# AdaLN block with attention and routed experts on one core: GpSimd's value scaling set in front of the routing of each step

**Profiler page.** The page is one execution under the profiler, slowest core; times in us unless marked ns, Lnnn a source line. Parts: engine busy times, 40 slices in busy tenths (PEclk is TensorE's granted clock), DMA queues, the critical chain, the costliest instruction groups (busy, mean ns, idle before and its releaser), DMA issues.

```text
span 1674.3 us, 43720 instructions
## 1 busy us (share of the span) xinstructions
PE 1463.9 (87%) x11021; PEld 1230.9 (74%) x11022; DVE 1090.5 (65%) x5097; ACT 978.0 (58%) x3360; POOL 1124.0 (67%) x2635
## 2 busy tenths in 40 slices
PE   6999899898898989888988985079999999999998
PEld 5787677677677767767767774068888888888887
DVE  4777677677666667767767764346666666666665
ACT  4997687677777777777777774023333333333333
POOL 3667877877787877787787786745555555555554
PEclk9999999899889988999999997579999999999999
DMA  8310010010010101001001001111111111111110
GB/s 197 90 42 20 22 36 19 20 36 19 19 29 27 19 20 37 19 20 37 19 20 37 15 19 25 13 31 38 33 28 33 32 36 34 30 33 36 37 34 8
DMA packets 76330, 55.22 MB, mean 33 GB/s; under 512 B 32735, under 2 KB 69954, under 8 KB 76224
## 3 DMA queue, kind: packets, MB, share of 16 engines
q1 hardware_dynamic: 65120, 35.75, 8.5%
q0 software_dynamic: 11104, 18.44, 4.0%
HBM read 37.00 MB, written 19.03 MB: 33 GB/s over the span
## 4 chain that ended last, share of the span: by engine, by line
PE 36%; POOL 31%; issue 21%; DVE 4%; ACT 4%; POOLq 2%; DMA 1%; DVEq 0%; SPq 0%
PE bank L809 10%; PE bank L435 7%; PE bank L437 6%; PE bank L436 6%; POOL vn L1205 5%; PE bank L797 5%; ACT s_sb L1570 2%; POOL token_ids L650 2%; DVE s_sb L1689 2%; POOL first L587 2%; POOL spare L408 1%; POOL in_order L586 1%; POOL above L583 1%; POOL rstd L459 1%; POOL hmul L463 1%
## 5 line engine op out<-in xcount | busy, mean ns | idle before, releaser
L1570 ACT ACTIVATE s_sb<-s_sb,smin 128x256 f32<-128x256 f32 (+1 forms) x1024 | 454.3, 454 | 158.5 <-DVE smin L1689 157.3
L1689 DVE CUSTOM_DVE_ANT_0 s_sb<-bank,causal 128x256 f32<-128x256 f32 (+1 forms) x1024 | 295.4, 353 | 54.5 <-issue 44.5
L1415 PE MATMUL bank<-s_sb,vn 128*64 128x256 f32 (+1 forms) x2048 | 221.4, 360 | 41.1 <-POOL vn L1205 41.1
L1205 POOL TENSOR_TENSOR vn<-v_sb,rz 128x256 f32<-128x256 f32 x256 | 157.7, 616 | 134.8 <-DVE rz L1680 130.7
L865 ACT ACTIVATE act_sb<-bank 128x512 f32<-128x512 f32 x138 | 82.7, 599 | 256.9 <-PE bank L437 256.9
L408 POOL TENSOR_TENSOR spare<-ones 128x1 f32<-128x1 f32 x420 | 100.8, 240 | 196.1 <-DVE y_sb L939 183.4
L1400 PE MATMUL bank<-qk_sb 64*128 64x256 f32 (+1 forms) x2048 | 220.5, 358 | 2.8 <-DVE v_sb L1671 2.2
L1415 PEld LDWEIGHTS bank<-s_sb,vn 128*64 128x64 f32 x2048 | 138.0, 148 | 108.6 <-POOL vn L1205 37.8
L1400 PEld LDWEIGHTS bank<-qk_sb 64*128 64x128 f32 x2048 | 180.5, 203 | 43.9 <-issue 26.2
L435 PE MATMUL bank<-wgu_hi,hT_hi 128*128 (+1 forms) x483 | 183.6, 380 | 25.2 <-issue 22.2
L1570 ACT ACTIVATION_READ_ACCUMULATOR s_sb<-s_sb,smin 128x1 f32 x1024 | 203.0, 198 | 0.0
(11 more groups left out here) (244 smaller groups left out, 3627.5 us busy)
## 6 DMA issues: line engine op xcount, KB each, us to landing
mod_bc<-mod_table SPq DMA_DIRECT2D x32, 192.0 KB, 3.0
mod_bc<-mod_rows SPq DMA_DIRECT2D x32, 128.0 KB
token_rows<-hrow SPq DMA_DIRECT2D x32, 128.0 KB
token_rows<-x_all SPq DMA_DIRECT2D x32, 128.0 KB
token_rows<-mod_bc SPq DMA_DIRECT2D x32, 128.0 KB
stage<-in_L_attn_W_qkv_dram SPq DMA_DIRECT2D x1, 1536.0 KB, 8.3
token_rows<-cw SPq DMA_DIRECT2D x32, 48.0 KB
ids_sb<-token_ids,place_sb POOLq DMA_INDIRECT x72, 2.7
```

The costliest lines, as they stand in the source:

```text
L1205: pool.tensor_tensor(vn[:, j % 4].rearrange("p k (h d) -> p k h d", d=DH), v_sb[:, :, j * P:(j + 1) * P].rearrange("p k (h d) -> p k h d", ...
L1415: ins = pe.matmul(pZ[h * DH:(h + 1) * DH, p * S + k * P:p * S + S], vn[:, j % 4, k, h * DH:(h + 1) * DH], src[:, 0:S] if k == 0 else src[: ...
L1570: ins = act.activation(s_sb[:, n, cols], s_sb[:, n, cols], ACT.Exp, bias=smin[:, n, k:k + 1], scale=-1.0, accum_out=zsum[:, j % 4, k, h:h ...
L1689: ins = dve.tensor_tensor_reduce(s_sb[:, n, cols], pS[j % 2 * 2 + h][:, cols], causal[:, cols], 1.0, 3e38, ALU.add, ALU.min, smin[:, n, k: ...
```

**Starting point.**

| what | value |
| --- | --- |
| time, median of 3 runs | 1669.12 us (1663.62 to 1672.58) |
| the profiled execution's own time | 1676.07 us |
| its span | 1674.3 us |
| mean granted TensorE clock | 0.935 |
| TensorE matmul busy | 1463.9 us (87%) |
| VectorE busy | 1090.5 us (65%) |
| ScalarE busy | 978.0 us (58%) |
| GpSimd busy | 1124.0 us (67%) |
| chain that ended last, largest shares | TensorE 36%, GpSimd 31%, issue 21% |

**Task.**

```python
h = _layernorm(x) * (1 + ca) + sa
normed = h * rsqrt(mean(h * h) + EPS)
q, k, v = split(normed @ W_qkv.T + b_qkv)            # 16 heads of 64
scores = where(causal_mask, -inf, einsum('bqhd,bkhd->bhqk', q, k))
attn = softmax(scores, axis=-2)
z = einsum('bhqk,bkhd->bqhd', attn, v)
x = x + ga * (z @ W_o.T + b_o)
h = _layernorm(x) * (1 + cb) + sb
sc = sigmoid(h @ gate_weight.T) + gate_bias          # 32 experts, 4 groups
# the two best groups by the sum of their two best; in them the six best experts;
# weights = their sigmoids, normalized, times 0.2; anchor = group of the best expert
out = routed_experts(h, weights) + shared(h) + 0.1 * anchor(h)
return x + gb * out
```

**Modification.** In each step GpSimd's `scale_v` for the first pair of the step, g, stands ahead of the step's routing (`selection`, `group_scores`, `mask_groups` and `group_codes`, `one_more` and `pick`), directly behind the scaling of the pair before it and, at u = 0, the first half of the next sequence's norm. It used to stand behind the routing. The instructions, their operands and their waits are the same; nothing moves on the other engines.

```diff
@@ in sequence(b, par) of GpSimd
                         rstd_of(b + 1, 1 - par)
                         if not is_first(b):
                             center1(pool, b + 1)
+                    scale_v(g, 2 * u, b * 4 + (2 if u < QUADS // 2 else 4))
                     if u == 0 and not below(b, 3):
                         selection(pool, b - 3)
                     if u == 1 and not below(b, 3):
@@
                         one_more(pool, b - 2)
                     if u == 3 and not below(b, 3):
                         pick(pool, b - 3)
-                    scale_v(g, 2 * u, b * 4 + (2 if u < QUADS // 2 else 4))
                     if u == 0 and not is_last(b):
                         modulate(b + 1, 1 - par)
                     if u == 0 and not below(b, 2):
```

**Outcome.** The edit cost 16.0% of the run time.

The changed kernel takes 1936.9 us (median; 1933.9 to 1939.4) beside 1670.9 us before: the ratio is 1.160, 95% interval [1.155, 1.164], 266 us more. The predicted 1880 us were 57 us short; the time lies in the range of 1810 to 1945 us.

What follows compares the result with a forecast made beforehand. The prediction took GpSimd's routing to be on the path at u = 2 and u = 3: 6.4 us later in each of 29 sequences, 186 us, plus about 30 us of slow matmuls, gave 1880 us, range 1810 to 1945.

Steps and rivals of the forecast that it cites:

- Step 1: At u = 2 the routing, behind the wait for `rz`, releases TensorE 3.1 us later, shifting the scores of u = 3.
- Step 2: Behind TensorE's new wait at u = 2, a slow stretch of matmuls may add 1 us, about 30 us in all.
- Step 3: At u = 3 scaling and routing follow the shifted `rz`; the list's rest comes another 3.3 us later, 6.4 us with u = 2.
- Step 4: The delays at u = 2 and u = 3 add to 6.4 us per sequence, 186 us for 29 sequences (3 to 31).
- Step 5: At the list's end, the last `vn` TensorE waits for comes 6.4 us later per sequence; VectorE waits for `wpick` as long.
- Step 6: At u = 0 and 1 of each sequence nothing on the path moves.
- The way in which it might have ended not slower: Earlier `vn` cuts TensorE's 2.40 us wait in each of 29 sequences, giving 1600 us; faster by over 0.5%: 0.02.

**Why the time went up by 16%, and what of the prediction held.**

The main cause: GpSimd works its list in order, and the change put a wait for a late input (the reciprocals `rz` of the step's first pair) ahead of routing that was ready and that used to fill this wait. Ahead of the routing GpSimd now stands idle for 2.6 us at u = 2 and for about 6.1 us at u = 3 of each sequence, and then does the routing with others waiting for it. Moving the scaling at u = 2 alone cost 112 us, at u = 3 alone 96 us, at u = 0 and 1 together 5.5 us, and all of it 266 us. The busy times of VectorE, ScalarE and GpSimd stayed within 1%; a sequence went from 32.4 to 41.0 us (means of four each).

That GpSimd does not let later ready instructions pass a waiting one is seen in the changed kernel's trace (2.58 us idle with the routing's inputs there, and the routing right behind). The Trainium skill, "TensorE: Matmul & The Clock Gate", section "Architectural detail: the array is 16× 32×32, not 1× 128×128", says of GpSimd's queue that it is strictly first in, first out; the trace agrees.

**Step 1, u = 2: TensorE would get the routing's result 3.1 us later.** Right. Its wait for `before` went from at most 0.6 us to 3.83 us in nearly every sequence. In the four sequences read of each trace it goes on 4.2 us behind the start of pair g's `rz`, where it was 0.4 or 1.0 us. That `rz` itself comes 0.6 or 0.9 us earlier in the sequence, so that the instant at which TensorE goes on lies 2.8 us later.

**Step 2, the slow stretch behind that wait: 1 us a sequence.** This is the term that was mis-sized; it measured 2.6 us. The trace of before had shown matmuls at half pace behind a 2.40 us idle time (8 in 1.55 us against 16 in 1.52 us), so that the stretch was foreseen, but not how much of TensorE's work up to the scores lay in it. The granted clock is 0.50, the 1.2 GHz level, from 615.5 to 620.0 us, directly behind 3.83 us of idling; the output projection, `attend` (2.83 instead of 1.52 us) and the scores (2.33 instead of 1.58 us) all run in it, one behind the other, and the masks wait for the scores. From TensorE's going on to the first mask it took 6.1 us instead of 3.5. With 24 matmuls whose output nobody reads put into the wait, the clock stayed at 1.00, `attend` took 1.52 us, the first mask came 3.5 us behind TensorE's going on, and the kernel took 1866.1 us instead of 1936.9: 71 us, 2.4 for each of 29 sequences. The step that failed was to price this stretch by a guess of 1 us and not by doubling the work that stands between the wait and the scores in the trace of before: 3.5 us lie between them there, nearly all TensorE's, so that half the pace could add up to 3.5 us. The Trainium skill, "TensorE: Matmul & The Clock Gate", section "HAM oscillation — how this bites in real kernels", describes a kernel whose waits between bursts of matmuls throw the clock back each time; the same is seen here at u = 2 of every sequence, and the run with the extra matmuls shows that it costs 71 us.

**Step 3, u = 3: the rest of GpSimd's list would come another 3.3 us later.** Right: 3.2 us. Behind `rz` of the first pair there used to follow 3.3 us to the end of `pick` and scaling, since `pick` was already under way when `rz` came; now the whole of `pick` and the scaling follow, 6.5 us.

**Step 4, the two places add up along one path, over 29 sequences.** Right in its form, and more than a sum. Each alone costs 3.9 and 3.3 us a sequence, together 7.2; the whole change costs 9.2 (266 us over 29). With u = 2 moved alone, `rz` at u = 3 is late too, but the routing, still ahead of the scaling, fills the wait down to 0.51 us, and what stands behind starts 0.8 us after `rz`. With both moved nothing fills it, and it is 6.21 us, where it is 3.39 us with u = 3 moved alone. So one step's delay is softened by the next step's filler, or not.

**Step 5, the path goes through the last `vn`, and VectorE waits for `wpick` as long.** Both happen, and the first alone is enough for the time. VectorE does stand 4.11 us for `wpick`, and in the changed kernel TensorE is held at the end of the sequence by the masks behind that wait, for 6.5 us in the sequence read and 2.9 us in the one before it, and by the last `vn` for 1.0 us at most. With VectorE's wait moved behind the next sequence's masks, these masks started 4 to 7 us earlier, TensorE then idled 5.9 to 6.2 us for the last `vn`, and the time was 1933.8 us instead of 1936.9. What the masks alone would hold, with GpSimd's list shorter, was not run.

**Step 6, at u = 0 and 1 nothing on the path moves.** Nearly right: 5.5 us, 0.35% [0.03, 0.67], when only these two are moved.

**The way in which it might have ended not slower** (TensorE's wait for the last `vn` cut by an earlier scaling) asks for a scaling that gates a waiting `attend`. The one moved is that of the first pair, for which no `attend` was waiting; the last pair's, for which TensorE waited 2.40 us, stands at the end of the list, and the move put it later. The prediction also reads that wait as one of each of 29 sequences. In the trace of before it stands in every second one (at 428.73, 493.49 and 558.35 us, and so on); between them TensorE waits 2.4 to 3.2 us for VectorE's masks instead.

The sum by the measured terms is 2.8 + 2.6 + 3.2 = 8.6 us, against 3.1 + 1.0 + 3.3 = 7.4 foreseen, whose 215 us make 1884 us with the time before; the forecast was put at 1880. Of the 57 us between 1880 and 1937 us the 1.6 us of the clock are about 46 (1.6 x 29). The sum of 8.6 us comes from four sequences of each trace, the 9.2 us from the whole kernel; the nine sequences of the kernel before between 624 and 907 us took 31.1 to 32.5 us, mostly less than the 32.4 us of the four.

**What to carry to other kernels.**

On an engine that works in order, an instruction whose input comes late belongs behind independent work that others wait for, at the place where its input just arrives; ahead of that work it turns its wait into everyone's. Look for each candidate when its input is made and when its output is wanted: here the input came up to 6.2 us after the new place, and nobody wanted the output early. And when a change opens a wait on TensorE, price what follows at the lower clock as well, from the busy time between the wait and the next handover.

**What the runs showed of the hardware beyond that.**

- A gap of 3.83 us in front of TensorE's work was followed by a granted clock of 0.50 for at least 4.5 us; with 3.12 us of extra matmuls in the same gap and 0.89 us left idle, the clock stayed at 1.00. TensorE's busy time over the whole kernel rose from 1463.9 to 1549.0 us with the same instructions.
- At the end of every second sequence VectorE starts its next reciprocal 3.0 to 3.3 us after its last instruction, and the profile names nothing that it waited for (in the changed kernel at 635.67 us, 3.23 us, "issue"). The kernel before has it as well (6 times between 560 and 960 us), there ahead of the masks for which TensorE waits 2.4 to 3.2 us. The loop's body holds two sequences, which suggests the jump back. But in the run with the sums over `wpick` moved, whose loop is the same, the pause is gone: no reciprocal there starts over 1 us late with "issue" as the reason. So it is no fixed cost of the jump, and its cause stays open.
